# Context transposes read through a float32r name, with a float32r identity

## The edit

The ring gets a second name, `ring_words`, a float32r tensor at the same place of SBUF. A second identity in float32r is made by GpSimd, as the fourth of the constants. The context transposes read the second name and the second identity and write PSUM as float32r; TensorE waits for the fourth constant ahead of them.

```diff
-    CONSTS = 2 + 3 + 9 + E + 3
+    CONSTS = 2 + 1 + 3 + 9 + E + 3
...
+        ident_r = sb("ident_r", [P, P], F32R)
...
+        with ExitStack() as same:
+            ring_words = parts_of_arena("ring_words", {64: 32}, same)[64][:].rearrange("p (g t d) -> p g t d", g=4, t=4)
...
             step(nc.gpsimd.memset(ones[:], 1.0))
+            step(nc.gpsimd.tensor_copy(ident_r[:], ident[:]))
...
                         for t in range(4):
-                            last = nc.tensor.transpose(psum[:, banks_of("ctx", pair, 2 * blk + half) + f % 2, t * P:(t + 1) * P],
-                                                       ctx_ring[:, g % 4, t, f * P:(f + 1) * P], ident[:])
+                            bank = psum[:, banks_of("ctx", pair, 2 * blk + half) + f % 2, t * P:(t + 1) * P]
+                            last = nc.tensor.transpose(bank.bitcast(F32R), ring_words[:, g % 4, t, f * P:(f + 1) * P], ident_r[:])
...
             for n in range(WARM):
                 nc.tensor.transpose(psum[:, 7, 0:P], ident[:], ident[:])
+            pe.wait_ge(consts_ready, 4)
             transpose_context(0, 0)
```

## What the kernel has to compute

```python
def _L0_xattn_ref(q, kv, mem, w_q, w_kv, w_concat):
    ...
    c = jnp.concatenate([mem, kv], axis=1)
    qh = (q @ w_q).reshape(B, L, N_HEAD, D_HEAD).transpose(0, 2, 1, 3)
    kvp = c @ w_kv
    k, v = (kvp[..., :D_HEAD], kvp[..., D_HEAD:])
    attn_score = jnp.einsum('bhid,bjd->bhij', qh, k) / np.sqrt(D_HEAD)
    attn_prob = jax.nn.softmax(attn_score, axis=-1)
    out = jnp.einsum('bhij,bjd->bhid', attn_prob, v)
    ...
x = x + _L0_xattn_ref(_layernorm(x, axis=-1), ctx_1024, ctx_1024, L0_xattn_w_q, L0_xattn_w_kv, L0_xattn_w_concat)
x = x + _L0_attn_ref(_layernorm(x, axis=-1), L0_attn_w_qkv, L0_attn_b_qkv, L0_attn_w_proj, L0_attn_b_proj)
x = x + _L0_ffn_ref(_layernorm(x, axis=-1), L0_ffn_gate_w, L0_ffn_Wu, L0_ffn_Wv, L0_ffn_Wo)
```

## The kernel as it stood

| | |
|---|---|
| time, median of 3 runs | 1499.58 us (1499.03 to 1499.77) |
| profiled execution: own time, span | 1499.46 us, 1497.4 us |
| TensorE matmul, weight load | 1471.0 us (98%), 997.4 us (67%) |
| VectorE, ScalarE | 1338.8 us (89%), 1143.1 us (76%) |
| context transposes (L1490), products (L1503) | 512 in 61.5 us, 256 in 58.5 us |
| granted TensorE clock | full in all 40 slices |

### Its profile

How to read it: one execution, slowest core, us unless ns; L and a number is a source line. 1 busy time by engine, 2 the same in 40 slices (tenths; PEclk the granted TensorE clock), 3 DMA queues, 4 the chain that set the end, 5 groups by cost and what they waited for, 6 DMA issues and landing times.

```text
span 1497.4 us, 43050 instructions
## 1 busy us (share of the span) xinstructions
PE 1471.0 (98%) x19476; PEld 997.4 (67%) x19476; DVE 1338.8 (89%) x1068; ACT 1143.1 (76%) x1360; POOL 38.6 (3%) x49
## 2 busy tenths in 40 slices
PE   9999799999999999999999999999999999999998
PEld 6676466666666666666666666666666678877787
DVE  3867999999999999999999999999999997685666
ACT  3446699999999999999999999999999953134211
POOL 1010400000000000000000000000000000000000
PEclk9999999999999999999999999999999999999999
DMA  9838140000000000003000000000000020140001
GB/s 357 293 130 247 36 108 2 2 2 2 2 2 2 2 2 2 2 2 107 2 2 2 2 3 2 2 2 2 2 2 2 2 106 1 53 117 0 0 1 56
DMA packets 39052, 62.53 MB, mean 42 GB/s; under 512 B 3346, under 2 KB 14674, under 8 KB 38482
## 3 DMA queue, kind: packets, MB, share of 16 engines
q1 hardware_dynamic: 38868, 59.76, 12.3%
HBM read 51.27 MB, written 2.10 MB: 36 GB/s over the span
## 4 chain that ended last, share of the span: by engine, by line
PE 86%; DVE 9%; ACT 2%; issue 1%; DMA 1%; DVEq 0%; SPq 0%; ACTq 0%
PE psum L1667 29%; PE psum L1716 28%; PE psum L1462 11%; PE psum L1685 7%; PE psum L1490 4%; PE psum L1503 3%; DVE arena L1171 3%; DVE late_parts L924 1%; PE psum L1882 1%; PE psum L1884 1%; PE psum L1883 1%; DVE bn L890 1%; ACT arena L694 1%; DMA arena<-in_ctx_dram 1%; ACT arena L549 0%
## 5 line engine op out<-in xcount | busy, mean ns | idle before, releaser
L1171 DVE TENSOR_TENSOR arena<-arena 128x2048 bf16<-128x2048 f32 (+1 forms) x456 | 1010.9, 2288 | 9.1 <-ACT arena L694 8.8
L694 ACT ACTIVATE arena<-psum 128x1024 f32<-128x1024 f32 x1024 | 960.7, 1033 | 58.9 <-PE psum L1667 58.9
L1716 PEld LDWEIGHTS psum<-arena 128*128 128x128 bf16 x14560 | 565.3, 98 | 220.6 <-DVE arena L1171 8.3
L1667 PE MATMUL psum<-arena 98*128 98x512 f16 x2048 | 611.4, 379 | 5.6 <-ACT arena L694 4.1
L1716 PE MATMUL psum<-arena 128*128 128x65 f16 x14560 | 593.1, 193 | 3.2 <-DVE arena L1171 3.2
L1462 PE MATMUL psum<-late_parts 128*128 128x512 f32 x864 | 204.4, 392 | 2.4 <-DVE late_parts L924 2.4
L1667 PEld LDWEIGHTS psum<-arena 98*128 98x128 f16 x2048 | 130.6, 98 | 106.9 <-ACT arena L694 102.2
L1462 PEld LDWEIGHTS psum<-late_parts 128*128 128x128 f32 x864 | 160.6, 188 | 37.2 <-DVE late_parts L924 2.1
L1685 PE MATMUL psum<-arena,resid 128*33 128x512 f32 x448 | 117.9, 605 | 0.0
L940 DVE COPY arena<-psum 128x1024 f32<-128x1024 f32 x32 | 39.1, 1222 | 55.0 <-PE psum L1490 54.9
L860 ACT ACTIVATE arena<-psum 128x512 f32<-128x512 f32 x16 | 9.6, 598 | 89.2 <-PE psum L1462 89.2
(11 more groups left out here) (189 smaller groups left out, 667.5 us busy)
## 6 DMA issues: line engine op xcount, KB each, us to landing
arena<-in_ctx_dram SPq DMA_DIRECT2D x32, 1024.0 KB, 7.4
arena<-in_L_attn_w_qkv_dram SPq DMA_DIRECT2D x3, 1024.0 KB, 9.5
resid<-in_x_dram SPq DMA_DIRECT2D x4, 512.0 KB, 8.9
arena<-arena SPq DMA_DIRECT2D x8, 256.0 KB, 4.2
arena<-in_L_ffn_Wu_dram SPq DMA_DIRECT2D x8, 256.0 KB, 5.0
arena<-in_L_ffn_Wv_dram SPq DMA_DIRECT2D x8, 256.0 KB, 5.1
arena<-in_L_ffn_Wo_dram SPq DMA_DIRECT2D x2, 1024.0 KB, 9.5
out_dram<-resid SPq DMA_DIRECT2D x8, 256.0 KB, 2.2
```

The source lines that it names most:

```text
L694: nc.scalar.activation(place_of(g), psum[:, sl:sl + 2, :].rearrange("p a n -> p (a n)"), ACT.Exp, scale=SCALE).then_inc(s["exp_done"], 1)
L1171: nc.vector.tensor_tensor(prob_lo[:, first - 1:first - 1 + size].rearrange("p a n -> p (a n)"), both, hi, ALU.subtract).then_inc(s["lo_rea ...
L1667: last = nc.tensor.matmul(psum[:, 2 * (g % 2) + a, :], kparts[0:3 * DH + 2, first:first + P], qparts[0:3 * DH + 2, b * H + h, :], start=Tr ...
L1716: mm = nc.tensor.matmul(psum[:, 4 + n % 2, t * OC:(t + 1) * OC], lhs, v, start=first and a == 0 and t == 0 and part == 0, stop=False, skip ...
```

## Measured

The edit hardly moved the run time (-0.49%).

| | before | after |
|---|---|---|
| time, median (range), runs | 1499.32 us (1499.03 to 1499.77), 4 | 1492.11 us (1491.06 to 1493.75), 4 |
| ratio, 95% interval | | 0.9951 (0.9940 to 0.9963) |
| profiled execution: own time, span | 1499.46 us, 1497.4 us | 1493.75 us, 1491.7 us |
| context transposes, busy | 61.5 us | 49.5 us |
| products with `wkv`, busy | 58.5 us | 61.7 us |

The kernel is 7.2 us faster, just under half of the 15 us that were forecast. The profiled execution after is the slowest of its four, so its trace shows a gain of only 1497.4 - 1491.7 = 5.7 us. Its mean granted clock over the span is 0.991, that of the other three 0.994 to 0.996, so it may also show more of the lost clock than the median has.

What follows compares the result with a forecast made beforehand. TensorE was taken to set the pace where the change acts; 9 us (second batch) + 1.5 us (between projections) + 5 us (first batch) = 15 us, so 1499.6 - 15 = 1484.5 us, between 1477 and 1492.

Steps and rivals of the forecast that it cites:

- TensorE sets the pace in the context stage, and a gain there is carried to the end: Second batch's waits alternate 32 context transposes (3.49 us) with 16 key/value products (3.58 us); nothing changes after the context stage.
- 128 columns at 57 to 70 ns, 40 to 52 ns saved, 20 to 27 us at most: Each of 512 context transposes, 109 ns before, priced from the query projection's 227 ns for 512 columns.
- 1.3 us a pair, limited by the copies out of PSUM: Second batch: a pair's transposes shrink from 3.49 to about 2.2 us, waiting for copies; seven pairs give about 9 us.
- 1.5 us between the projections: Context transposes between the two projections: 1.5 us more saved.
- 5 us in the first batch, limited by transfers: First batch: a pair's transfers need about 6.7 us where TensorE takes 7.2, so they become the limit; 5 us saved.
- The way to end slower: gaps lower the clock: New TensorE gaps lower its clock, sixteen 3.58 us products take up to twice as long, near 1515 us; slower: chance 0.04.

## Afterwards

### Why the prediction came out too large

The main cause of the measured 7.2 us is that a context transpose costs about 24 ns less, 85 ns for 109, on a path where TensorE set the pace; 512 x 24 ns = 12.3 us is the most that this can give. From it come off a lower TensorE clock in the first batch, which came with the change (with the first three blocks put back to float32 the clock stayed full and the kernel gained 8.7 us), and small waits for transfers and copies.

- **TensorE sets the pace in the context stage, and a gain there is carried to the end.** Right. In the trace after, the second batch gains 5.0 us, from the second query projection (1.08 us earlier than before) to its last value transposes (6.04 us earlier), and 5.7 of those 6.04 us are left at the end. With the transposes of the second batch alone changed the kernel gained 4.8 us.
- **The term that was mis-sized: 128 columns at 57 to 70 ns, 40 to 52 ns saved, 20 to 27 us at most.** This was the step that failed most. It scaled the 227 ns of a 512-column float32r product down by its columns. Idle float32r transposes, with no load or copy near them, take 87 ns, so the saving is 20 to 25 ns, about half. Where a product streams few columns, something that doesn't shrink with them sets the pace: a plain float32r product with 128 weight columns takes 112 ns with 128 streamed columns and with 64, and 59 ns with 64 weight columns and 128 streamed, so there it is the load of the weights. That the load sets the 87 ns of the transposes too, and that the 512-column product hides it, is likely but was not varied. The Trainium skill, in "TensorE: Matmul & The Clock Gate", section "Back-to-back issue gap", gives about 81 ns for a stream of weight loads and products of 128 columns. The 84 to 89 ns of the transposes come near it, the 112 ns of the plain float32r product do not. An estimate from that page would be 512 x (109 - 81) = 14 us at most.
- **1.3 us a pair, limited by the copies out of PSUM.** Wrong in size and in its limit: a pair took 0.73 us less (6.93 for 7.66 us), since TensorE remained slower than the copies; VectorE still waits 49 us for transposes. The seven pairs gave 5.0 us in place of 9.
- **1.5 us between the projections.** 0.3 us: the saving there would be 0.75 us, and a copy of ScalarE holds the last eight transposes, which start 0.50 us behind the one before them where the others follow after 0.09 us. Here the limit named in the forecast does bind, since four halves follow one another and nothing lies between.
- **5 us in the first batch, limited by transfers.** 0.8 us in the trace after (the first projection at 71.47 us, 72.26 before). Not the transfers but the clock took it: 1.2 GHz from 8.5 to 18.7 us, with the first 16 products at 5.67 us instead of 3.58, and again for 3.4 us from 56.3 us, with 16 products at 4.76 us. With the first three blocks' transposes put back to float32 the clock stayed full and the kernel took 1490.53 us, 1.6 us less than with all blocks changed (in the traces 3.4 us less: 1488.3 against 1491.7 us); the first projection began 4.0 us earlier than before, close to the forecast's 5, and then waits for blocks do show, about 1 us.
- **The way to end slower: gaps lower the clock.** The mechanism came, but over 14 us of the first batch and for two groups of products, so it took back part of the gain and not all of it; the third fall, at 169 us behind the context stage, took 0.3 us at most (6.04 us gained ahead of it, 5.7 us at the end). The forecast leaned on a clock column that stood at full from the start, which the pace of the first transposes contradicts: 213 ns each up to 9.6 us, 109 ns behind.

What makes the clock fall is shown only so far: with float32r transposes between the waits for the first blocks it fell at 8.5 us in both kernels traced, with float32 ones in the same places, and idle times of 1.5 and 1.3 us in one kernel and 1.3 and 1.4 us in another, it didn't. Whether their shorter work or the moment at which the pauses fall decides was not separated. A fill of these pauses with idle float32 transposes kept the clock full up to 160 us too, and brought the end of the context stage 3.0 us forward, but that kernel lost 3 us at a branch behind it; a load of code is the likely reason, which was not tried.

### What to carry to other kernels

To price a small product, take the start-to-start time of a product of that same shape, with its own weight load, and not a wide one scaled by its columns: here that came out at 57 to 70 ns where 87 ns were measured. When the work of TensorE shrinks between waits, look at the granted clock of the very stretch, since what follows may run at half of it (and check its first microseconds by the pace of equal instructions, since the column can lack the rise); where the pauses are set by transfers anyway, the longer instruction can be left there at no cost, and here leaving it in three of 32 blocks made the kernel faster. And an instruction count that changes ahead of a branch is part of an experiment, and its wait has to be read.

### What the runs showed of the hardware

- A float32r transpose takes 87 ns from start to start and a plain float32r product of the same shape 112 ns; their weight loads last 142 and 192 ns in the records.
- A plain float32r product with 128 weight columns and 64 streamed takes 112 ns at the full clock and 213 ns at half of it, so its pace follows the clock; with 64 weight columns and 128 streamed it takes 59 ns at the full clock (six starts) and 107 ns at half.
- A float32r transpose takes 127 ns at the lower clock against 87 ns at the full one. A float32 transpose takes 213 ns in the first microseconds against 109 ns later.
- The granted clock has no record of the start: in all six traces the first float32 transposes run at half of their later pace, up to 9.6 us in the kernel before and up to 4.2 to 6.1 us in the others, while the column shows the full clock.
- In the attention stage a bf16 product with 128 weight columns and 65 streamed takes 0.49/16 = 31 ns. The Trainium skill, "TensorE: Matmul & The Clock Gate", section "Weight-path perf modes — Fast Weight Load (FWL) and DoubleRow", says that the fast weight load is used for 128 weights and not for FP32; 31 ns against 112 ns agrees with that, if float32r counts as FP32, which no run here tests.
- The wait at the branch before the score products was 1.5 to 1.6 us in four kernels and 3.8 and 4.6 us in the two with idle products added. In those two alone a 16 KB instruction packet begins inside the wait, 3.0 us before the first score product; that it is the cause was not tried.
